# Two graph diffusion steps rewritten around DMA transposes of 16-bit halves

### What does this kernel compute?

```python
def _adj_from_feats(Xa, W1, W2, W3):
    Q = Xa @ W1
    K = Xa @ W3
    logits = Q @ W2 @ K.T / TAU
    order = jnp.argsort(-logits, axis=1)
    vals = jnp.take_along_axis(logits, order, axis=1)
    probs = jax.nn.softmax(vals, axis=1)
    csum = jnp.cumsum(probs, axis=1)
    k_i = jnp.sum(csum < P_TOP, axis=1) + 1          # P_TOP = 0.9
    keep = jnp.arange(n)[None, :] < k_i[:, None]
    ...                                              # scatter back
    return jax.nn.softmax(masked, axis=1)

R = S / jnp.clip(S.sum(axis=1, keepdims=True), 1e-12)   # S: adjacency + identity
for s in range(2):
    A = _adj_from_feats(Xa, W1, W2, W3)
    Xf = R @ Xf
    Xa = A @ Xa
    Z = Z + (Xf @ U1s[s] + Xa @ U2s[s])
Y = X + Z                                            # then a layer norm
```

### Which lines change?

The diffusion step is written anew. (1) Weights, Xf and, in step one, the product are split into two 16-bit halves side by side, and a DMA transposes both at once; TensorE makes no transposes in these steps. ScalarE writes the high half, VectorE the low one. (2) All large products are three 16-bit products of halves (`split_matmul`); only the logits stay fp32. (3) Step one computes Xa @ U2 of the next step as well (`u3`, `h_rows`), so step two multiplies its weights with that and needs no transpose of its product. (4) Step one makes 7 evaluations instead of 8, 4 of them on ScalarE; step two 12, of which ScalarE makes 7 instead of 5. A later cut is the former times one of two constants. (5) Step one leaves ties to the exact search, which a row with more than one and a half cut values of surplus calls; step two keeps the tie arithmetic in `decide`, and VectorE both marks ties and adds them. (6) The tiles' weights have two buffers instead of three, and the product of a tile is used a turn later. The core of the diff, added lines with the context that stays; the deleted lines are the function shown above:

```diff
-HALVINGS = (8, 12)
-SCALAR_HALVINGS = (4, 5)
+HALVINGS = (7, 12)
+SCALAR_HALVINGS = (4, 7)
...
+def next_cut(k, evaluations):
+    if k + 1 < evaluations:
+        return halving(k + 1) / halving(k), halving(k + 1)
+    return (1.0 + 1e-6) / halving(k), 1.0
...
+def split_matmul(pe, out, left, right, first=True, final=True, chunks=range(KT)):
+    terms = [(a, b, k) for a, b in ((0, 0), (0, 1), (1, 0)) for k in chunks]
+    for n, (a, b, k) in enumerate(terms):
+        last = pe.matmul(out, left(a, k), right(b, k), start=first and n == 0, stop=final and n == len(terms) - 1)
+    return last
...
+            def turn(t, lane):
+                if exists(t, 2) and exists(t, 0):
+                    sp.wait_ge(logits, t + 1)
+                    load_q(t + 2, lane)
+                if exists(t, -2):
+                    if first_step:
+                        sp.wait_ge(a_low, t - 1)
+                        wait(sp, h_done, t - 2)
+                        sp.sem_inc(turn_ready, 1)
+                        sp.dma_start_transpose(a_turned, a_halves.rearrange("p a n -> p (a n)")).then_inc(a_landed, 16)
+                    else:
+                        sp.wait_ge(mixed, 2 * (t - 1))
+                        sp.dma_start(y_out[tile_rows(t - 2), :], result).then_inc(y_stored, 16)
+                if exists(t, -1):
                     if not first_step:
...
+                        wait(sp, mixed, 2 * (t - 1))
+                        sp.dma_start(y_old, y_in[tile_rows(t - 1), :]).then_inc(y_landed, 16)
+                    sp.wait_ge(p_low, t)
+                    wait(sp, product, t - 2)
+                    sp.sem_inc(turn_ready, 1)
+                    sp.dma_start_transpose(turned[:, 1 - lane, :, :], halves.rearrange("p a n -> p (a n)")).then_inc(p_turned, 16)
+                    sp.wait_ge(x_low, t)
+                    wait(sp, x_used, t - 1)
+                    sp.sem_inc(turn_ready, 1)
+                    sp.dma_start_transpose(x_turned, x_halves.rearrange("p a n -> p (a n)")).then_inc(x_landed, 16)
                     if first_step:
...
+                        sp.dma_start(xf_rows[tile_rows(t - 1), :, :], x_halves).then_inc(x_stored, 16)
+                if first_step and exists(t, -2):
+                    sp.wait_ge(qk_kept, 2 * (t - 1))
+                    sp.dma_start(queries_of(q_out, t - 2), q_stage[0:64, :]).then_inc(q_stored, 16)
+                    sp.wait_ge(h_low, t - 1)
+                    sp.dma_start(h_rows[tile_rows(t - 2), :, :], h_halves).then_inc(h_stored, 16)
+                    sp.wait_ge(z_kept, t - 1)
+                    sp.dma_start(y_out[tile_rows(t - 2), :], result).then_inc(y_stored, 16)
...
+                for k in range(scalar_steps):
+                    cut = first_cut if k == 0 else of(nxt, NEG_CUT)
+                    enough, lacking = next_cut(k, all_steps)
+                    pool.wait_ge(half_passed, passes(t + 1, k + 1))
+                    chain.link(pool.tensor_tensor(of(nxt, LACK), of(nxt, SIGNS), nodes, ALU.add))
+                    chain.link(pool.tensor_tensor(of(nxt, LACK), of(nxt, LACK), half, ALU.mult))
+                    chain.link(pool.tensor_tensor(of(nxt, LACK), of(nxt, LACK), cut, ALU.mult))
+                    chain.link(pool.tensor_tensor(of(nxt, LACK), of(nxt, LACK), of(nxt, TARGET), ALU.add))
+                    pool.wait_ge(passed, passes(t + 1, k + 1))
+                    chain.link(pool.tensor_tensor(of(nxt, LACK), of(nxt, LACK), of(nxt, RELUS), ALU.subtract))
+                    pool.sem_inc(lacking_known, 1)
+                    chain.link(pool.tensor_scalar(of(nxt, LACK), of(nxt, LACK), 0.0, enough - lacking, ALU.is_le, ALU.mult))
+                    chain.link(pool.tensor_tensor(of(nxt, LACK), of(nxt, LACK), ratios[:, k + 1:k + 2], ALU.add))
+                    chain.link(pool.tensor_tensor(of(nxt, NEG_CUT), of(nxt, LACK), cut, ALU.mult))
+                    if k + 1 < scalar_steps:
                         pool.sem_inc(searched, 1)
...
+                chain.link(pool.tensor_tensor(of(nxt, CUT), of(nxt, NEG_CUT), minus_one, ALU.mult))
+                pool.sem_inc(searched, 1)
...
+            def low_of_probs(t):
+                dve.wait_ge(p_high, t)
+                dve.scalar_tensor_tensor(halves[:, 1, :], spare, AT_SCALE, halves[:, 0, :], ALU.mult, ALU.subtract).then_inc(p_low, 1)
...
+            def halve(chain, e, cut, target, k, new):
+                enough, lacking = next_cut(k, all_steps)
+                chain.link(dve.scalar_tensor_tensor(junk_dve, e, cut, e, ALU.is_gt, ALU.mult, accum_out=below))
+                chain.link(dve.tensor_scalar(keep, below, target, enough - lacking, ALU.is_ge, ALU.mult))
+                chain.link(dve.tensor_scalar(new, keep, lacking, cut, ALU.add, ALU.mult))
...
+                here = exists(t, 0)
+                e, target = probs[:, lane, :], of(lane, TARGET)
+                chain = Chain(dve, dve_chain, t * dve_links)
+                def search(first, last):
+                    for k in range(first, last):
+                        halve(chain, e, of(lane, CUT) if k == scalar_steps else hi, target, k, hi)
+                if not first_step:
+                    if exists(t, peek):
+                        row_max(t + peek, 1 - lane)
+                    if exists(t, -2):
+                        finish_product(t)
+                if here:
+                    dve.wait_ge(searched, passes(t + 1, 0))
+                    search(scalar_steps, scalar_steps + 1)
+                if first_step and exists(t, -2):
+                    finish_product(t)
+                if exists(t, -1):
+                    low_of_probs(t)
+                if here:
+                    search(scalar_steps + 1, all_steps - 1)
+                if exists(t, -1):
+                    low_of_spread(t)
+                if first_step and exists(t, peek):
+                    row_max(t + peek, lane)
+                if here:
+                    search(all_steps - 1, all_steps)
+                    narrow_to_eight(chain, lane, e, target)
+                if first_step and exists(t, -2):
+                    low_of_mix(t)
+                if here:
+                    decide(t, chain, lane, e, target)
+                    assert chain.n == dve_links, (chain.n, dve_links)
...
+            def narrow_to_eight(chain, lane, e, target):
+                chain.link(dve.scalar_tensor_tensor(spare, e, hi, e, ALU.is_le, ALU.mult, accum_out=below))
                 chain.count(dve.tensor_tensor(s_hi, of(lane, TOTAL), below, ALU.subtract))
...
+                chain.link(dve.max(top8, spare))
                 chain.link(dve.tensor_tensor_scan(sums8, ones8, top8, s_hi, ALU.mult, ALU.add))
...
+                chain.link(dve.scalar_tensor_tensor(cross8, sums8, target, top8, ALU.is_ge, ALU.mult, accum_out=rest))
+                chain.count(dve.tensor_tensor(s_above, sums8[:, 7:8], rest, ALU.subtract))
                 chain.link(dve.tensor_reduce(w, cross8, AXIS.X, ALU.max))
...
                 chain.link(dve.scalar_tensor_tensor(spare, e, w, e, ALU.is_ge, ALU.mult, accum_out=sl))
...
+            def decide(t, chain, lane, e, target):
+                if first_step:
+                    chain.link(dve.tensor_tensor(surplus, sl, s_above, ALU.subtract))
+                    chain.count(dve.scalar_tensor_tensor(flags[:, 0:1], w, 1.5, surplus, ALU.mult, ALU.is_lt))
+                    chain.link(dve.reciprocal(norm, sl))
+                    chain.link(dve.transpose(flags_t, flags))
+                    chain.link(dve.tensor_reduce(worst, flags_t, AXIS.X, ALU.max))
+                    for k in range(4):
+                        chain.count(dve.tensor_scalar(quarter[0:1, k:k + 1], worst[32 * k:32 * k + 1, :], 1.0, None, ALU.mult))
+                    chain.wait()
+                    chain.link(dve.tensor_reduce(verdict, quarter[0:1, :], AXIS.X, ALU.max))
+                    chain.count(dve.tensor_scalar(column(inv_norm, t), norm, 1.0 / AT_SCALE, None, ALU.mult))
...
+                dve.wait_ge(fallback, (t + 1) * narrow_links)
+                if first_step:
+                    dve.sem_inc(refined, 1)
+                else:
+                    wait(dve, p_turned, 16 * t)
+                    dve.tensor_scalar(tied, spare, w, corr, ALU.is_equal, ALU.mult).then_inc(refined, 1)
+                    dve.wait_ge(refined, t + 1)
+                    dve.tensor_tensor(spare, spare, tied, ALU.add).then_inc(added, 1)
...
+                    cut = first_cut if k == 0 else of(nxt, NEG_CUT)
+                    if k == 0:
+                        act.wait_ge(exp_done, t + 2)
+                        act.wait_ge(ready, 2)
+                    else:
+                        act.wait_ge(searched, passes(t + 1, k))
+                    act.activation(junk_act, e, ACT.Sign, bias=cut, accum_out=of(nxt, SIGNS)).then_inc(half_passed, 1)
+                    act.wait_ge(half_passed, passes(t + 1, k + 1))
```

(207 more changed lines are left out.)

459 lines of the change are left out of this document (189 added, 270 removed).

### What did one profiled run look like?

One profiled execution on the slowest core, in us unless ns is written; L12 is line 12 of the kernel. 1 busy time (PEld: TensorE's weight loads), 2 busy tenths in 40 slices (PEclk: granted clock), 3 DMA queues, 4 the chain that ended last, 5 costly groups with the idle time before them and its releaser, 6 DMA issues. The chain is left out here.

```text
span 2900.1 us, 32387 instructions
## 1 busy us (share of the span) xinstructions
PE 2210.0 (76%) x8779; PEld 973.8 (34%) x8779; DVE 1857.3 (64%) x3267; ACT 1302.4 (45%) x1485; POOL 1046.6 (36%) x1884
## 2 busy tenths in 40 slices
PE   4969999876578888887847787774677660798989
PEld 2522222234234444443413333332333330343434
DVE  3159999824687777677478868788776746613421
ACT  2447777613355566556234555543455412621200
POOL 0011111121255556555336556564655604001100
PEclk9979999988679999998957888886888885899999
DMA  5320000020100000000040000000000022503111
GB/s 197 115 70 0 30 30 0 0 98 33 38 15 22 25 20 20 21 24 20 23 154 8 8 13 12 8 16 1 16 8 8 15 83 110 231 0 97 27 29 40
DMA packets 67876, 122.19 MB, mean 42 GB/s; under 512 B 21704, under 2 KB 26696, under 8 KB 63624
## 3 DMA queue, kind: packets, MB, share of 16 engines
q1 hardware_dynamic: 64880, 119.11, 11.7%
q10 hardware_dynamic: 2848, 1.58, 0.2%
HBM read 86.00 MB, written 30.47 MB: 40 GB/s over the span
## 5 line engine op out<-in xcount | busy, mean ns | idle before, releaser
L1030 DVE SCALAR_TENSOR_TENSOR scratch<-arena 128x2048 int8<-128x2048 f32 x185 | 493.6, 2668 | 171.4 <-POOLq L997 171.2
L1207 ACT ACTIVATE scratch<-arena 128x2048 int8<-128x2048 f32 x135 | 270.0, 2000 | 418.7 <-POOLq L991 233.9
L528 DVE SCALAR_TENSOR_TENSOR arena<-arena,scratch 128x1024 f32<-128x1024 f32 x256 | 312.8, 1285 | 38.5 <-ACT arena L505 38.5
L505 ACT ACTIVATE arena<-arena,scratch 128x1024 f32<-128x1024 f32 x256 | 273.1, 1139 | 94.6 <-PE banks L577 84.5
L1297 PE MATMUL banks<-eye,arena 128*128 128x128 f32 x512 | 113.7, 381 | 238.8 <-POOL arena L972 235.0
L1210 ACT ACTIVATE scratch<-arena 128x2048 int8<-128x2048 f32 x135 | 269.7, 1998 | 2.6
L571 PE MATMUL banks<-arena,scratch 128*64 128x512 f32 x1024 | 240.7, 609 | 33.2 <-DVE arena L528 26.5
L1309 PE MATMUL banks<-arena 128*128 128x512 f32 x512 | 236.9, 611 | 0.8 <-ACT arena L1236 0.6
L1317 PE MATMUL banks<-arena 128*128 128x512 f16 x1024 | 229.3, 383 | 0.0
L1274 PE MATMUL banks<-arena 64*128 64x512 f32 x256 | 146.1, 720 | 78.2 <-ACT arena L1215 50.7
L972 POOL TENSOR_TENSOR arena<-arena 128x2048 f32<-128x2048 f32 x32 | 180.1, 5627 | 46.2 <-DVE arena L1101 41.7
(11 more groups left out here) (268 smaller groups left out, 3726.7 us busy)
## 6 DMA issues: line engine op xcount, KB each, us to landing
arena<-in_adj_t SPq DMA_DIRECT2D x16, 1024.0 KB, 4.8
arena<-in_adj SPq DMA_DIRECT2D x16, 1024.0 KB, 7.4
arena<-u_rows SPq DMA_DIRECT2D x4, 2048.0 KB, 9.5
x_rows<-arena SPq DMA_DIRECT2D x8, 1024.0 KB, 4.3
y_rows<-arena SPq DMA_DIRECT2D x32, 256.0 KB, 2.0
arena<-x_rows SPq DMA_DIRECT2D x2, 4096.0 KB, 18.2
arena<-in_x SPq DMA_DIRECT2D x4, 1024.0 KB, 14.2
arena<-in_x SPq DMA_DIRECT2D x1, 4096.0 KB, 16.1
```

Source lines behind the costliest of these rows:

```text
L505: act.activation(weights[:, slot * 4 + q, :], u_all[r % 2][:, q, :], ACT.Exp, bias=bias).then_inc(exp_done, 1)
L528: dve.scalar_tensor_tensor(w, w, d_at(m.dst_floor, t, quad * 4 + q), m.adj_t[:, t, half * HALF:(half + 1) * HALF], ALU.max, ALU.mult).then ...
L1030: chain.link(dve.scalar_tensor_tensor(junk_dve, e, old, e, ALU.is_gt, ALU.mult, accum_out=below))
L1207: act.activation(junk_act, probs[nxt], ACT.Sign, bias=of(nxt, NEG_CUT), accum_out=of(nxt, SIGNS)).then_inc(half_passed, 1)
```

### How fast was the old version?

| | before |
|---|---|
| median of three runs | 2902.26 us |
| profiled execution, its own time | 2902.11 us |
| span of the profiled execution | 2900.1 us |
| TensorE busy in the span | 2210.0 us (76%) |
| VectorE busy | 1857.3 us (64%) |
| ScalarE busy | 1302.4 us (45%) |
| GpSimd busy | 1046.6 us (36%) |
| mean granted TensorE clock, share of full | 0.877 |
| DMA transposes, 16 of 128x1024 16-bit in the last stage, issue to landing | 3.0 us (median) |

### What did the forecast say?

ScalarE's search of the next tile and VectorE's refining run side by side, the longer setting the pace (ScalarE in step two); 2902 - 120 - 50 + 25 = 2757 us, range 2690 to 2840.

### What happened to the run time?

Faster: a run takes 4.4% less time than it did.

The changed kernel takes 2773.78 us (median of four runs, 2771.57 to 2775.49) against 2901.81 us, a ratio of 0.9555 (95% interval 0.9538 to 0.9571). Its profiled execution has a span of 2771.7 us.

A forecast was written before the change was run, and what follows sets the result against it.

The forecast's parts named there:

- Step one: 120 us forecast: First diffusion step: VectorE about 29 us a tile, ScalarE about 31, taken as 33 instead of 40.6; 16 x 7.5 = 120 us saved.
- TensorE did fit below it: Both diffusion steps: TensorE, with transposes on the DMA and three 16-bit products instead of fp32, should fit below ScalarE and VectorE.
- Step two: 50 us gain forecast: Second diffusion step: ScalarE's 49 us a tile bounds it, VectorE takes 42; about 3 us a tile, 50 us in all, saved.
- The tie add "mostly hidden": Second diffusion step: ScalarE bounds the tile, so the tie add, now on VectorE, is mostly hidden.
- 25 us for splitting the weights and the deeper pipeline: Both diffusion steps: splitting weights into halves and the deeper pipeline cost perhaps 25 us.
- The strongest way to end slower: First diffusion step: wider bracket sends tiles to exact search, some 62 us each; four give about 3005 us; slower: chance 0.10.
- The wide DMA transposes: Diffusion steps: wide DMA transposes are off the path unless over 20 us; a 128x1024 one landed in 3.0 us.

### Why was the prediction right, and where its terms were not?

The prediction gave 2757 us with 2690 to 2840 as its range; 2773.8 us were measured. The main cause of the gain is step one, which got 141.5 us shorter: 77 us from its lighter search (one evaluation less, tie work dropped), 64 us from the rest of the rewrite. Step two gave 14.5 us of that back, and the kernel gained 128 us. That the sum came within 17 us is partly luck: step one did 21.5 us better than its term, step two 64.5 us worse than its own, and the 25 us set aside for splitting the weights and filling the pipeline covered part of the difference.

An evaluation sums a row's weight above a trial cut; on ScalarE it is two passes, with small operations on GpSimd between one evaluation and the next. A turn is the time from one tile to the next.

**Step one: 120 us forecast, 141.5 measured.** The step was that GpSimd's tie add and TensorE's transposes leave the loop, that one evaluation and the tie work fall away, and that ScalarE's search of the next tile then sets a turn of 33 us. The mechanism was right: ScalarE's busy time and its waits for GpSimd fill 117 of the 123.5 us of four turns. The size was off: the turn fell from 41.1 to 30.9 us, the 31 that the forecast had counted for ScalarE, without the 2 us that it put on top. TensorE did fit below it, but only just, with 116.7 us busy in the four turns:

```profile
1083.30:1206.80 123.50, 116.70 (x562) 52.11 (x560) 97.28 (x160) 92.06 (x100) 63.85 (x135) 0.99 0.35 79
...
ACT scratch L1284 <- POOLq L1014: 25.3, 11, 4.2
DVE scratch L1059 <- POOLq L1016: 19.2, 4, 4.8
PE banks L169 <- ACT arena L1314: 6.8, 4, 2.2
```

The first row has the stretch, its length, and the busy time of TensorE's matmuls and weight loads, VectorE, ScalarE and GpSimd, then the granted clock, the DMA share and GB/s; the others have who waited for whom, us in total, times, longest. Step one's length, in us, splits the cause:

| | eight evaluations, tie work kept | seven evaluations | tie work dropped | both |
|---|---|---|---|---|
| rest of the step as before | 712.1 | 675.7 | not tried | not tried |
| rest of the step as changed | 647.7 | 604.2 | 603.0 | 570.6 |

The rest of the rewrite is worth 64 us with eight evaluations and the tie work, and the lighter search another 77 (32 to 44 for the evaluation, by the rest of the kernel, and 34 to 45 for the ties). In the kernel before, four turns of step one (1007.36 to 1171.87 us) show waits that the rewrite took away, with the same columns:

```profile
ACT scratch L1207 <- POOLq L969: 27.0, 4, 6.8
DVE arena L1026 <- ACT arena L1228: 26.0, 8, 6.5
PE banks L1297 <- POOL arena L972: 21.1, 4, 5.4
```

ScalarE waited 6.8 us a turn for GpSimd to compute the first cut, which is a constant now; TensorE's transposes waited for GpSimd's tie add, and VectorE 6.5 us a turn for ScalarE's copy of what had been transposed. How the 64 us divide between the constant first cut, GpSimd's fewer operations, the tie add moved to VectorE, the DMA transposes, the 16-bit products and the later use of the product stays open: no run tried them apart.

**Step two: 50 us gain forecast, 14.5 us loss measured.** This term failed, and it is the one that made the whole 17 us too low. The forecast moved two evaluations to ScalarE and put its seven at 6.3 us each, about 2 of them for GpSimd, a turn of 49; they take 7.0 ((52.7 - 3.7) / 7, the 3.7 us being the exponential and the high halves at the turn's start), a turn of 52.7, against 53.3 before. The missing piece is GpSimd, 2.7 us for each evaluation (132.7 us of waits in seven turns of seven evaluations): a small operation of GpSimd that begins while VectorE makes a pass over two inputs in SBUF, the on-chip memory, ends only with that pass, so the rest between evaluations is up to 6.6 us instead of 1.4. With five evaluations on ScalarE and seven on VectorE, and nothing else changed, step two took 857.9 us instead of 970.9 and the kernel 2659.95 us. So the move of two evaluations to ScalarE cost 113 us, and it hid a gain of 956.4 - 857.9 = 98 us that the rewrite has in step two as well. The Trainium skill, "SBUF — State Buffer", says in the section "Who interferes with whom" that a VectorE instruction with two inputs in SBUF contends with a GpSimd instruction that reads SBUF, and in the section "Summary: rules for kernel authors" that the second to issue fully blocks. The trace agrees: 2.19 us for a 0.19 us operation that started 0.21 us after such a pass, while the eight-maximum search, which has one input, let GpSimd's operations through at 0.19 us.

**The tie add "mostly hidden".** It was not: leaving both tie passes (marking the tied values and adding them) out of step two gave 40 us back (2733.5 us), though VectorE waited some 14 us for GpSimd in each turn. VectorE had the time for the add, but the add blocks GpSimd, which ScalarE waits for: that wait fell by 2.3 us a turn, and so did the turn.

**25 us for splitting the weights and the deeper pipeline.** Too small in step two: from its first exponential to its third 89.3 us pass (1320.86 to 1410.13 us) where 53.8 passed before (1464.00 to 1517.78), 35.5 more, since ScalarE now makes the first tile's evaluations too, which VectorE made before. With five evaluations on ScalarE the same stretch took 70.3 us (1321.19 to 1391.46), so 19 of the 35.5 come from the two evaluations moved. The other 16.5 lie in its first turn (28.9 us against 11.9), in which ScalarE still makes five evaluations that VectorE made before; no run took them alone. This start is more than all that step two lost: from its third exponential to its last it was 8.5 us faster than before, and behind the last 11.9.

**The strongest way to end slower**, tiles of step one that fall back to the exact search because seven halvings leave a wider bracket, did not come about: its search pass ran ten times in the whole kernel, for one tile of step two.

```profile
L1187 DVE SCALAR_TENSOR_TENSOR scratch<-arena,norm x10: 2350/2350/2353, 1812.3 to 1844.4; 128x2048 int8<-128x2048 f32 x10
```

**The wide DMA transposes** were rightly left out of the sum. A 128x4096 one lands after 6.7 us (the line of the issue in the changed kernel, landing as min/median/max), under the 20 us that the prediction allowed:

```profile
DMA to landing us min/median/max: 6.6/6.7/7.7
```

### What carries over to other kernels?

A loop over two engines with a third between them for scalar work can be as long as its chain and not as its busiest engine (step two: a turn of 52.7 us, with VectorE busy for 35.9 and ScalarE for 33.5): count each hand-over with the worst wait of the engine in between, and move work to the engine that waits, here VectorE, not to the chain. A pass on an engine with idle time isn't free when it blocks an engine of the chain; look at the durations of the small operations that run beside it. And when a rewrite also shifts the balance of work, put the old balance back alone: here one constant had taken back the whole gain of step two.

### What did the hardware show that was not expected?

GpSimd's 128x1 operations take 0.19 us, or the rest of VectorE's current 2.3 us pass: the first of an evaluation has a minimum of 189 ns, a mean of 668 over the kernel and a maximum of 2129. It depends on the pass. Over the two steps, 231 of the 241 operations that began inside a 128x2048 pass over two inputs in SBUF (one tensor read twice counts as two) ended after it, and the other 10 had begun within 0.01 us of its start; none of the 170 that began inside the eight-maximum search or the row maximum, which read one input, took longer than 0.24 us. The pass that marks ties has one input too, takes 1.35 us, and held all 14 that began inside it. A DMA transpose of four times the size (128x4096 against 128x1024) lands after 6.7 us instead of 3.1, about twice.
